# A vision tower of patches, causal attention and mixture-of-LoRA attention: dense head outputs, inverted sums by way of a small tile, Q/K in three blocks, a new order of all programs

## What was changed

- The heads' outputs are copied by DMA from the sparse 128-row tile to `packed`, 96 rows in two chunks; the projection contracts these two, with the bias in a 97th row.
- The sums are copied by DMA to a tile of 108 x 44, inverted there once per stage and pair, written to DRAM and read back broadcast over 16 rows per head (`spread`); GpSimd multiplies once per stage. The selector products are gone.
- Q and K are computed in three blocks of 128 rows (eight heads of Q, four of Q with four of K, eight of K).
- Image loads are issued by GpSimd, one image at a time, with a semaphore for each.
- All five programs are laid out anew: one body touches pairs i - 2 to i + 3, with the stages in another order and the slot and the waits of each given at its call. The masks of both passes stay products on TensorE, as before.

The core of the diff follows; the new bodies of ScalarE and VectorE and the second half of TensorE's are left out.

```diff
 FC = D // 2
+QK = 2 * D // 3
+QK_BLOCKS = 3
...
-        wo_s = [sb("wo1_s", [128, GROUPS, D]), sb("wo2_s", [128, GROUPS, D])]
+        wo_s = [sb("wo1_s", [97, 2, D]), sb("wo2_s", [97, 2, D])]
         id_s = sb("id_s", [128, 128])
...
-        parts = [sb(f"parts{s}", [FC, 4, PARTS, PT], BF16) for s in range(2)]
-        rest = sb("rest", [FC, 4, PT])
+        parts = [sb(f"parts{s}", [QK, QK_BLOCKS, PARTS, PT], BF16) for s in range(2)]
+        rest = sb("rest", [QK, QK_BLOCKS, PT])
...
-        inv = [[sb(f"inv{s}{g}", [128, PT]) for g in range(GROUPS)] for s in range(2)]
+        packed = [sb(f"packed{s}", [2 * 3 * HD + 1, 2, PT]) for s in range(2)]
+        spread = [sb(f"spread{s}", [2 * 3 * HD, 2, PT]) for s in range(2)]
+        tot = [sb(f"tot{s}", [9 * HEADS, PT // 9]) for s in range(2)]
+        inv_d = [nc.dram_tensor(f"inv_dram{s}", (GH, GROUPS * PT), F32, kind="Internal").ap() for s in range(2)]
...
...
+            def stack(s, n, m, r):
+                q8 = (0, Qs[s], Q_SLOTS, slice(0, 128), slice(0, 8))
+                q4 = (0, Qs[s], Q_SLOTS, slice(0, 64), slice(8, HEADS))
+                k4 = (1, Ks[s], K_SLOTS, slice(64, 128), slice(8, HEADS))
+                k8 = (1, Ks[s], K_SLOTS, slice(0, 128), slice(0, 8))
+                if later(n) and r == 0:
                     sp.wait_ge(p2_mm[s].sem, p2_mm[s].at(n - 1, 12))
                     hold_wait(sp)
-                for m in (2 * qk, 2 * qk + 1):
-                    heads = slice(6 * (m % 2), 6 * (m % 2) + 6)
-                    for r in range(PARTS):
-                        sp.wait_ge(done[r].sem, done[r].at(n, m + 1))
-                        for slot in slots[r]:
-                            sp.dma_start(dst[HD * slot:HD * (slot + 1), heads, :],
-                                         parts[s][:, m, r, :]).then_inc(stack_in[qk][s].sem, 16)
+                part = (hi_done[s], mid_done[s], lo_done[s])[r]
+                sp.wait_ge(part.sem, part.at(n, m + 1))
+                for qk, dst, slots, rows, heads in ([q8], [q4, k4], [k8])[m]:
+                    for slot in slots[r]:
+                        sp.dma_start(dst[HD * slot:HD * (slot + 1), heads, :],
+                                     parts[s][rows, m, r, :]).then_inc(stack_in[qk][s].sem, 16)
+            def pack_heads(s, n):
+                sp.wait_ge(av_copied[s].sem, av_copied[s].at(n, 6))
+                if later(n):
+                    sp.wait_ge(inv_out[s].sem, inv_out[s].at(n - 1, 16))
+                sp.dma_start(tot[s][:, :],
+                             O[s][HD:128:32, :, :].rearrange("h g (p c) -> h (g p) c", p=9)).then_inc(sums_in[s].sem, 16)
+                if later(n):
+                    sp.wait_ge(wo_mm[s].sem, wo_mm[s].at(n - 1, 2))
+                for h in range(GH):
+                    sp.dma_start(packed[s][48 * (h % 2):48 * (h % 2) + 48, h // 2, :],
+                                 O[s][32 * h:32 * h + HD, :, :]).then_inc(packed_in[s].sem, 16)
+            def save_inverse(s, n):
+                sp.wait_ge(inverted[s].sem, inverted[s].at(n, 1))
+                if later(n):
+                    sp.wait_ge(spread_in[s].sem, spread_in[s].at(n - 1, GH * 16))
+                sp.dma_start(inv_d[s].rearrange("h (p c) -> (h p) c", c=PT // 9),
+                             tot[s][:, :]).then_inc(inv_out[s].sem, 16)
+            def spread_sums(s, n):
+                sp.wait_ge(inv_out[s].sem, inv_out[s].at(n, 16))
+                if later(n):
+                    sp.wait_ge(divided[s].sem, divided[s].at(n - 1, 1))
+                for h in range(GH):
+                    sp.dma_start(spread[s][48 * (h % 2):48 * (h % 2) + 48, h // 2, :],
+                                 inv_d[s][h:h + 1, :].to_broadcast([HD, GROUPS * PT])).then_inc(spread_in[s].sem, 16)
...
+            def body(i):
+                i_2 = i - 2
+                i_1 = i - 1
+                i0 = i
+                i1 = i + 1
+                i2 = i + 2
+                if live(i_2):
+                    store(i_2)
+                if live(i_1):
+                    pack_heads(1, i_1)
+                if live(i0):
+                    stack(1, i0, 0, 0)
+                if live(i_1):
+                    save_inverse(1, i_1)
+                if live(i0):
+                    stack(1, i0, 0, 1)
+                    stack(1, i0, 0, 2)
+                    stack(1, i0, 1, 0)
+                if live(i_1):
+                    spread_sums(1, i_1)
+                if live(i0):
+                    stack(1, i0, 1, 1)
+                    stack(1, i0, 1, 2)
+                    stack(1, i0, 2, 0)
+                    stack(1, i0, 2, 1)
...
+            def load_x(n, b):
+                if later(n):
+                    pool.wait_ge(patch_mm.sem, patch_mm.at(n - 1, b + 1))
+                    hold_wait(pool)
+                img = x[bass.ds(pool.snap(2 * n + b), 1)].rearrange("o c (g p) w -> c (o p) g w", p=PATCH)
+                for c in range(CHANNELS):
+                    for s in range(2):
+                        r = XR * s + PATCH * c
+                        pool.dma_start(xb[r:r + PATCH, b, :, 0:IMG - QH * s],
+                                      img[c, :, :, QH * s:IMG]).then_inc(x_in[b].sem, 16)
+            def rsqrt(which, n, b):
+                used = (h0_normed, n1_normed, n2_normed)[which]
                 if later(n):
                     pool.wait_ge(used.sem, used.at(n - 1, b + 1))
                 pool.wait_ge(var_done[which].sem, var_done[which].at(n, b + 1))
                 pool.tensor_tensor(rstd[which][:, 2 * b:2 * b + 2, :], ve[which][:, 2 * b:2 * b + 2, :],
                                    half_s[:, 0:2, :], ALU.pow).then_inc(rstd_done[which].sem, 1)
-            def cut(s, n, m):
+            def cut_mid(s, n, m):
                 pool.wait_ge(rest_done[s].sem, rest_done[s].at(n, m + 1))
                 hold_wait(pool)
                 pool.tensor_copy(parts[s][:, m, 1, :], rest[:, m, :]).then_inc(mid_done[s].sem, 1)
+            def cut_lo(s, n, m):
                 pool.wait_ge(mid_done[s].sem, mid_done[s].at(n, m + 1))
                 pool.tensor_tensor(parts[s][:, m, 2, :], rest[:, m, :], parts[s][:, m, 1, :],
                                    ALU.subtract).then_inc(lo_done[s].sem, 1)
...
-            def divide(s, n, g):
-                pool.wait_ge(inverted[s].sem, inverted[s].at(n, g + 1))
+            def divide(s, n):
+                pool.wait_ge(packed_in[s].sem, packed_in[s].at(n, GH * 16))
+                pool.wait_ge(spread_in[s].sem, spread_in[s].at(n, GH * 16))
                 hold_wait(pool)
-                pool.tensor_tensor(O[s][:, g, :], O[s][:, g, :], inv[s][g][:, :], ALU.mult).then_inc(divided[s].sem, 1)
...
+            def body(i):
+                i_1 = i - 1
+                i0 = i
+                i1 = i + 1
+                i2 = i + 2
+                i3 = i + 3
+                if live(i0):
+                    cut_mid(1, i0, 0)
+                    cut_lo(1, i0, 0)
+                    cut_mid(1, i0, 1)
+                    cut_lo(1, i0, 1)
+                    cut_mid(1, i0, 2)
+                    cut_lo(1, i0, 2)
+                if live(i_1):
+                    divide(1, i_1)
+                if live(i3):
+                    load_x(i3, 0)
+                if live(i2):
+                    rsqrt(0, i2, 0)
+                if live(i3):
+                    load_x(i3, 1)
+                if live(i2):
+                    rsqrt(0, i2, 1)
+                    rsqrt(1, i2, 0)
+                    rsqrt(1, i2, 1)
+                    cut_mid(0, i2, 0)
+                    cut_lo(0, i2, 0)
+                    cut_mid(0, i2, 1)
+                    cut_lo(0, i2, 1)
+                if live(i1):
+                    divide(0, i1)
+                if live(i2):
+                    cut_mid(0, i2, 2)
+                    cut_lo(0, i2, 2)
+                if live(i0):
+                    keep(1, i0)
+                if live(i1):
+                    rsqrt(2, i1, 0)
+                if live(i2):
+                    keep(0, i2)
+                if live(i1):
+                    rsqrt(2, i1, 1)
+            for i in range(-3, LOOP_FROM):
+                body(i)
+            with pool.Fori(LOOP_FROM, LOOP_TO) as i:
+                body(i)
+            for i in range(LOOP_TO, PAIRS + 1):
+                body(i)
...
-            def qk1(n, m):
+            def qk1(n, m, *held):
                 if m == 0:
                     pe.wait_ge(n1T_copied.sem, n1T_copied.at(n, 2))
-                if m >= 2:
-                    pe.wait_ge(rest_done[0].sem, rest_done[0].at(n, m - 1))
+                released(pe, held)
                 for c in range(2):
-                    mm = pe.matmul(ps[0:FC, 6 + m % 2, 0:PT], wqkv_s[0][:, c, m * FC:(m + 1) * FC], nT1[:, c, :],
+                    mm = pe.matmul(ps[0:QK, 6 + m % 2, 0:PT], wqkv_s[0][:, c, m * QK:(m + 1) * QK], nT1[:, c, :],
```

(210 more changed lines are left out.)

934 lines of the change are left out of this document (407 added, 527 removed).

## The program it belongs to

```python
h = patches @ W1 + b1;  h = gelu(layernorm(h) * ln_w + ln_b) @ W2 + b2      # _L0_tok_ref
h = concatenate([h, cls_tok])                                              # 197 tokens
h = h + causal_attention(layernorm(h), wq, wk, wv) @ wo.T                  # _L0_attn_ref
x = layernorm(h)                                                           # _L0_ffn_ref from here
probs = softmax(x @ Wg.T + bg);  combine = top-2 of probs, else 0
delta = 2 * (einsum((x @ A + ba) * combine, Bm) + combine @ bb)
q, k, v = x @ Wqkv.T + bqkv + delta
h = h + softmax(q @ k.T / 4) @ v @ Wproj.T + bproj
```

## Baseline

| | |
|---|---|
| median of three runs | 6480.15 us (6467.73 to 6486.22) |
| the profiled execution | 6453.81 us, its span 6452.0 us |
| busy: TensorE, VectorE, ScalarE, GpSimd | 89%, 58%, 36%, 24% |
| granted TensorE clock, mean | 0.937 |
| from the middle of one body to that of the next | 96.3 and 99.3 us (two bodies in a row) |
| TensorE busy from 200 to 6300 us | 5514.85 of 6100 us |
| the chain that ended last | TensorE 56%, VectorE 20% (maxima 10%, reciprocals 3%), issue 13%, DMA 6% |
| landing of a stack's DMA, of an image's | 2.7 us, 9.1 to 10.3 us (median) |

### Profiler output for the unedited kernel

How to read it: one execution, slowest core, us unless ns; L and a number is a source line. 1 busy time by engine, 2 the same in 40 slices (tenths; PEclk the granted TensorE clock), 3 DMA queues, 4 the chain that set the end, 5 groups by cost and what they waited for, 6 DMA issues and landing times.

```text
span 6452.0 us, 131186 instructions
## 1 busy us (share of the span) xinstructions
PE 5727.4 (89%) x45312; PEld 4384.2 (68%) x45312; DVE 3765.2 (58%) x7488; ACT 2302.8 (36%) x4416; POOL 1518.1 (24%) x1943
## 2 busy tenths in 40 slices
PE   4889999998999999988999999989889999989897
PEld 3666766776676776766766767766766777766675
DVE  1455665565656566556655655665565665566565
ACT  1233333333433333333333333334333333333332
POOL 2222222222222222222222222222222222222221
PEclk7899999999999999999999999999999999999998
DMA  3334334334244244243343342442442442433421
GB/s 59 62 57 79 58 60 76 57 64 70 58 70 68 55 75 68 52 78 60 58 76 57 64 75 57 65 70 57 71 68 54 77 66 55 78 61 58 77 53 30
DMA packets 569074, 411.62 MB, mean 64 GB/s; under 512 B 75643, under 2 KB 568355, under 8 KB 569037
## 3 DMA queue, kind: packets, MB, share of 16 engines
q1 hardware_dynamic: 559052, 407.50, 36.9%
q10 hardware_dynamic: 9984, 3.63, 0.4%
HBM read 154.30 MB, written 19.37 MB: 27 GB/s over the span
## 4 chain that ended last, share of the span: by engine, by line
PE 56%; DVE 20%; issue 13%; DMA 6%; ACT 2%; SPq 1%; POOL 1%; DVEq 0%; POOLq 0%; ACTq 0%
PE ps L431 11%; DVE mx L1092 10%; PE ps L647 8%; PE ps L622 7%; PE ps L480 7%; DMA Qs<-mT 6%; PE ps L658 4%; PE ps L559 3%; PE ps L583 3%; DVE inv L1112 3%; PE ps L540 2%; PE ps L541 2%; DVE n L1053 2%; DVE mxp L1101 1%; DVE st L1035 1%
## 5 line engine op out<-in xcount | busy, mean ns | idle before, releaser
L1092 DVE TENSOR_REDUCE mx<-ps 98x4 f32<-98x788 f32 (+2 forms) x1536 | 1297.3, 867 | 567.1 <-PE ps L583 560.0
L1112 DVE RECIPROCAL inv<-ps 128x396 f32<-128x396 f32 x384 | 1008.9, 2627 | 526.8 <-PE ps L658 526.7
L896 ACT ACTIVATE P<-ps 99x788 f32<-99x788 f32 (+2 forms) x1536 | 1063.6, 741 | 625.9 <-PE ps L622 623.3
L622 PE MATMUL ps<-Qs,Ks 99*99 99x197 bf16 (+2 forms) x6144 | 757.5, 260 | 124.4 <-DVE mx L1092 123.2
L431 PE MATMUL ps<-w_s,xb 96*98 96x192 f32 (+1 forms) x4096 | 767.6, 341 | 57.5 <-DMA xb<-in_x 57.5
L622 PEld LDWEIGHTS ps<-Qs,Ks 99*99 99x99 bf16 (+1 forms) x6144 | 625.2, 138 | 256.2 <-DVE mx L1092 151.1
L583 PE MATMUL ps<-Ks,Qs 96*98 96x197 bf16 (+2 forms) x6144 | 726.3, 245 | 78.4 <-DVE mx L1092 57.8
L431 PEld LDWEIGHTS ps<-w_s,xb 96*98 96x98 f32 (+1 forms) x4096 | 725.5, 257 | 91.8 <-issue 57.5
L559 PE MATMUL ps<-mask_s,idb_s 99*99 99x198 bf16 (+1 forms) x3072 | 553.6, 262 | 261.2 <-DVE mx L1092 110.2
L363 POOL TENSOR_TENSOR O<-O,inv 128x396 f32<-128x396 f32 x384 | 392.5, 1022 | 1655.0 <-DVE inv L1112 1655.0
L1085 DVE TENSOR_TENSOR rest<-ps,parts 96x396 f32<-96x396 f32 x512 | 288.7, 564 | 783.7 <-ACT parts L859 783.7
(11 more groups left out here) (96 smaller groups left out, 6496.3 us busy)
## 6 DMA issues: line engine op xcount, KB each, us to landing
Qs<-parts SPq DMA_DIRECT2D x1536, 74.2 KB, 2.7
Ks<-parts SPq DMA_DIRECT2D x1536, 74.2 KB, 2.7
xb<-in_x SPq DMA_DIRECT2D x384, 196.0 KB, 9.1
xb<-in_x SPq DMA_DIRECT2D x384, 189.0 KB, 10.3
out<-outb SPq DMA_DIRECT2D x256, 73.5 KB
Qs<-mT ACTq DMA_DIRECT2D x256, 13.9 KB
out<-outb SPq DMA_DIRECT2D x128, 0.8 KB
w_s<-in_w SPq DMA_DIRECT2D x1, 582.0 KB
```

Of the source, the lines that this page charges most:

```text
L622: mm = pe.matmul(ps[0:r, 2 * z + h // 2, c0 + lo:c0 + TOK], Ks[s][0:SR + PARTS, hd, tile_cols(2 * b + a)], Qs[s][0:SR + PARTS, hd, image_c ...
L896: nc.scalar.activation(dst, score_slot(u % 2, ROWS[a], lo, TOK - lo), ACT.Exp, scale=SCALE).then_inc(exp_done[s].sem, 1)
L1092: dve.tensor_reduce(mx[0:ROWS[a], b, a, GH * g:GH * (g + 1)].rearrange("p (k h) -> p k h", k=2), score_slot(u % 2, ROWS[a], 0, keys), AX_X ...
L1112: dve.reciprocal(inv[s][g][:, :], ps[:, 4, 0:PT]).then_inc(inverted[s].sem, 1)
```

## On the chip

Slower: a run takes 2.0% more time than it did.

The changed kernel takes 6604.62 us (median of four runs, 6588.72 to 6638.67) against 6478.71 us before: ratio 1.0203, 95% interval 1.016 to 1.0245. It is slower, by about 2% (the interval leaves open whether by more), where 5600 us were forecast. Its profiled execution took 6588.72 us, span 6587.0.

The account below looks back on a forecast made before the run. TensorE was taken to bound the kernel, busy 5727 of 6452 us. 6480 - 796 us of removed TensorE work = 5684, less a net 85 of idle time, gave 5600 us, range 5360 to 5900.

Parts of the forecast that it names:

- TensorE's work removed, 796 us: On TensorE: selector product, a third of the output projection and a quarter of Q/K go, together 796 us.
- the selector product: On TensorE: the product for the sums goes altogether, 331 us.
- the projection: Output projection on TensorE: two dense chunks instead of three sparse groups, a third off 558 us, so 186.
- the first attention's Q/K: On TensorE: three blocks of 396 columns instead of four, a quarter off 442 us, so 110.
- the second's: Second attention's Q/K on TensorE: three blocks instead of four, a quarter off 212 + 235 + 231 us, so 169.
- "Image loads move to GpSimd's queue": Image loads change queue; the forecast's sum gave this no time, and small DMAs' landings were taken as about 2.7 us.
- The new order takes idle time, 85 us net: TensorE's 725 idle us: new order takes some, deeper pipeline lengthens the ramps, a net 85 us off.
- The strongest way to slower, 6600 us: GpSimd's loads delay square roots, VectorE and maxima; with sums' trip, two 7 us stalls each per pair; slower 0.05.
- the sums' round trip: DMA chain of sums out, inverse to DRAM, spread, multiply; some 20 us of other TensorE work left over it.
- VectorE's relief: Reciprocals on VectorE fall from 1009 us to some 40, remainders and cuts lose a quarter; mostly slack, but shortens waits.

## Review

### Why the prediction was wrong

**The main cause.** The change moved the twelve image loads of a pair (2.3 MB) to GpSimd's queue, right behind the patch products. There they fill all 16 DMA engines for about 20 us, and the last DMAs that stack K for attention 2 are issued as the loads begin: one lands after 14.2 us, where the median is 2.7, and TensorE stands still for 9.3 us per pair, 546 us between 200 and 6300 us. The clock is at half in each such stall and for some microseconds of work behind it, so its mean was 0.877, against 0.973 without the loads. Without the loads the changed kernel took 5737 us instead of 6605; with the same loads on the same queue, but in two lots at other places, 5849 us. Of the 852 us by which the two spans differ (6587.0 and 5735.1), 479 are idle time of TensorE and 373 are busy time: the same matmuls took longer.

**TensorE's work removed, 796 us: right.** With loads left out of both kernels TensorE's busy time was 5694.4 us before and 4916.7 after: 778 us less. Term by term: the selector product 332 us (331 forecast), the projection 182 (186), the first attention's Q/K 108 (110), the second's 139 (169). A part of the 778 is clock and not removed work. In the kernel before the mean clock was 0.938 even without loads. In that run, from 3324 to 3328 us, TensorE was busy for 2.21 of 4 us and VectorE for 3.83, with the DMA engines idle, and the clock was 0.55; in the next 4 us TensorE was busy throughout and the clock still 0.59. The gate products, which the change leaves as they are, had means of 379 and 384 ns in that run, and of 311 and 301 ns in the changed kernel without loads. In the kernels with their loads only 438 us of the saving showed (5727.4 to 5289.3). The rest went back into slower matmuls: the first-pass group of 96 x 197 columns that follows the stall had a mean of 319 ns, and 259 ns with the loads in two lots.

**"Image loads move to GpSimd's queue", with no cost in the sum: the step that failed.** The forecast took each DMA's landing by itself, 2.7 us for a stack's and for the small transfers, whatever else was in flight. What was missing is that the loads come in one lump that takes all engines (the mean share of the engines, 37% before, hides it: 1.11 to 1.18 from 3348 to 3368 us), and that in each place where the lump was tried a DMA that TensorE needed next was late beside it. In the kernel before, with the lump behind the stacks on the same queue, the loads cost 152 us (6451 to 6300 without them); after the change 868 us. The move alone is not all of it. With the twelve loads put back where the kernel before has them, the changed kernel took 6258 us, so about 350 us come from the move, and the remaining 521 us (6258 - 5737) from the lump in the new order, where it meets the transposed maxima of attention 1 (359 us of waits). Even with the loads unmoved the time would have been outside the forecast's 5360 to 5900 us.

**The new order takes idle time, 85 us net: wrong.** Even without loads, TensorE's time not busy was 603 us before (6297.8 - 5694.4) and 818 us after (5735.1 - 4916.7), 215 more. So the change is worth 562 us without loads (6299.5 to 5737.1), not 881. Between the two kernels without loads TensorE's waits for the transposed maxima grew from 5 to 156 us, for ScalarE's exponentials from 36 to 119, for the K stack from 17 to 96 (most of them 1.4 us, once a pair); those for VectorE's maxima fell from 253 to 113. VectorE's relief was real, and the new order lost more than that to waits it leaves uncovered, most of them for DMA landings. How much of the 215 us comes from the order and how much from the Sync queue, which has twenty more DMAs to issue per pair at 0.6 us each, was not tried.

**The strongest way to slower, 6600 us: the time came out, by luck, for the mechanism was another.** It said that loads ahead of the square roots in GpSimd's program would hold VectorE and the maxima, and the sums' round trip TensorE. Six loads did take 3.6 us to issue, and VectorE waited 262 us for those square roots, 54 before, but TensorE had patches and passes to do meanwhile: its waits for what VectorE makes with them came to 11 us. With the square roots ahead of the loads and the loads behind the stack, the kernel still took 6570 us, for then the transposed maxima, 14 KB, met the loads: 615 us of waits. The sums' round trip cost TensorE 17.5 us in all; its heads' and spread DMAs landed in 2.6 and 2.3 us.

**The Sync queue and the clock as causes of their own: ruled out for the stall.** Without loads the Sync program is as full and the work denser in time, and the stall was gone and the clock 0.973.

### What to carry to other kernels

Before moving a bulk transfer, ask from the trace how long it fills the DMA engines and which small DMA the bottleneck engine needs in that time; another queue does not protect that DMA. If no gap is as long as the lump, split the lump: two lots of six loads, which land in 6.4 to 7.4 us (medians), each released by the landing of the critical stack before it, were worth 11% here (6605 to 5849 us), where moving the whole lump by some 12 us behind one stack brought next to nothing (6570 us). Putting a moved transfer back does not show what it cost before, for the order around it has changed: the same place cost 152 us in the old order and 521 us in the new. A lower mean clock beside a new stall can be the stall's own price, and goes when the stall goes.

### What the runs showed of the hardware

- A stack DMA of 99 KB has a median landing of 3.9 us in the changed kernel and took up to 14.2 us among twelve loads of 189 and 196 KB on GpSimd's queue. The 14 KB of transposed maxima were in use 3.6 us after their issue began in one body (3320.68 to 3324.24 us, engines' share 0.46) and 13.9 us after it behind the twelve loads (3351.84 to 3365.76, the loads behind the stack). TensorE waited up to 10.8 us for them beside loads on GpSimd's queue, and up to 7.0 us beside the same loads on the Sync queue behind attention 2's stack.
- After a 10.55 us stall the granted clock was 0.50 both in the stall and in the six working microseconds behind it.
- The same loads took 49,152 packets on GpSimd's queue (151 MB, 19.0% of the 16 engines' span in the changed kernel); on the Sync queue all packets together were 135,168 more (664,092 against 528,924) and that queue's share rose from 25.2% to 49.2%. Yet with the lump behind attention 2's stack the Sync queue gave the faster kernel (6331 us against 6570). That is not the queue alone: there the loads followed the stack's last issue at once (3332.5 us behind 3332.1), and on GpSimd's queue they waited for its landing and for two square roots (3343.8 behind 3338.7).
